# One-hots of edge columns laid out in pairs: two columns side by side, element by element

## The chip, the cores and the metric

The kernel runs on one core of a Trainium2 chip. The metric is the device time of one execution in microseconds (us); the profile is of one further execution, taken by the hardware profiler. The engines are TensorE (PE, with PEld for its weight loads), VectorE (DVE), ScalarE (ACT), GpSimd (POOL) and SyncE (SP), the last one a queue of DMAs.

## The reference

A graph of 3125 nodes with 128 features and 100000 edges goes through two residual blocks. The first adds up messages over the edges, the second is three relational convolutions with eight edge types; a layer norm without scale follows each.

```python
# block 0, with row, col = src, dst
h = x @ W_lin + b_lin
msg = h[col] + (edge_attr @ W_edge + b_edge)
u = relu(segment_sum(msg, row, 3125))
x = layernorm(x + u)

# block 1: three of these, relu behind the first two
def rgcn_conv(x, src, dst, etype, W, root, bias):
    seg = dst * 8 + etype
    sums = segment_sum(x[src], seg, 3125 * 8)
    cnt = segment_sum(ones, seg, 3125 * 8)
    h = (sums / maximum(cnt, 1)[:, None]).reshape(3125, 8, -1)
    return einsum('nrf,rfo->no', h, W) + x @ root + bias
x = layernorm(x + rgcn_conv_3(...))
```

## The kernel before, in words

The edges lie in a table of 128 partitions by 784 columns (COLS). The kernel first sorts them on the chip, and everything is steered by one-hots: VectorE compares an iota with a value per edge, and the 0/1 rows that come out are the operands of matmuls that count, look up and permute.

- **Rank** (up to 108 us) numbers the edges by window of `src`. POOL then scatters the edges' attributes to DRAM (`scatter`, L595), eight indirect DMAs a chunk, from staging buffers that ACT fills (`build_rows`, L637). There are four staging buffers; a build waits for the scatters of the chunk four before it.
- **Histogram** (L840 on TensorE, L1225 on VectorE): 49 groups of 16 columns (GC). For each group `pick_qf` (L1221) makes two one-hots with `pick_of` (L1217): `pick_q`, 16 x 100 elements per partition, and `pick_f`, 16 x 50. TensorE multiplies them column by column into counts (L843). Two buffers each.
- **Tables** (L1249 to L1354): starts of all cells.
- **Sort** (`sort_group` L921 on TensorE, `sort_picks` L1393 on VectorE, `rank_group` L671 on ACT): 51 steps of four blocks of four columns, software-pipelined: a step ranks group g and permutes group g - 2. VectorE runs in order. In block 0 it reads the last look-up of the group before (`take_looked`, L1369, waits for TensorE) and computes places (`place`, L1374); in every block it makes four one-hots `pick_hi` (L1405), each of which TensorE waits for before the two matmuls of a column (`permute`, L914); in block 1 it then makes `pick_lo` (L1410, 16 x 128) and, by `pick_ranked` (L1356), a copy of key bits and `pick_q` and `pick_f` of the next group; in blocks 2 and 3 half of `pick_d` each (`pick_dst`, L1360, 8 x 256). TensorE turns `pick_q` by a matmul with the identity (L885), looks the ranks up (L906), counts the column (L907) and adds to counts by `dst` and type (L910). ACT copies what TensorE's look-ups need from PSUM, and builds two chunks of scatter rows a group for the first 40 groups.
- **Gather** (L987 on TensorE, L1497 on VectorE): POOL gathers `x` rows for 101 chunks of eight tiles (L610); TensorE adds tiles by one-hots (L995). Between them run 250 steps for the second block: `pick_step` (L1483) makes the one-hot `sel_s` (L1485, 4 x 128) from `slot_lo`, which is F32, and TensorE turns it (L976).
- **Layers**: node sums, norm, and three times messages by type, store, gather and sum. Nothing of the change is in them.

The order of the work on an engine is that of the program; there is no scheduler.

A compare before has one value per column that is repeated along the elements, as in `values.unsqueeze(2).to_broadcast([P, GC, n])`.

Of the kernel before, what the change touches and what calls it, by code (L numbers as in the profile page):

```python
# [33 lines left out]
P = 128  # L34
# [13 lines left out]
def gnn_resnorm(nc, x, src, dst, edge_attr, edge_type, W_lin, b_lin, W_edge, b_edge, W1, root1, b1,  # L48
# [29 lines left out]
    BLK = 4  # L78
# [32 lines left out]
    with ctx:  # L111
# [83 lines left out]
        pick_f = [words(y_sb, at + par * GC * F1 // 2, GC * F1 // 2, F16).rearrange("p (c f) -> p c f", f=F1)  # L195
                  for par in range(2)]
        at += GC * F1
        pick_d = [words(y_sb, at + par * GC * P, GC * P, F16).rearrange("p (c d) -> p c d", d=2 * P)
                  for par in range(2)]
        at += 2 * GC * P  # L200
        block_j, block_r = words(y_sb, at, NS), words(y_sb, at + NS, NS)
        at += 2 * NS
        bits_st = words(y_sb, at, GC * KEYBITS, F16).rearrange("p (b c k) -> p b c k", b=2, k=KEYBITS)
        at += GC * KEYBITS
        assert at <= 2 * HALF
# [15 lines left out]
        sel_s = words(y_sb, at, BLK * P, F16).rearrange("p (b k m) -> p b k m", b=2, k=BLK)  # L221
# [16 lines left out]
        at += HI  # L238
        sel_t = words(y_sb, at, SPH * R).rearrange("p (s r) -> p s r", r=R)
# [9 lines left out]
        assert at <= SORT_AT + GC * (Q + F1 + 2 * P), at  # L249
# [23 lines left out]
        lo_f = take(2 * GC).rearrange("p (b c) -> p b c", b=2)  # L273
# [8 lines left out]
        pick_lo = take(GC * P, BF16).rearrange("p (b c m) -> p b c m", b=2, c=GC)  # L282
# [498 lines left out]
        def _(pe):  # L781
# [100 lines left out]
            def turn_q(n, par, c0):  # L882
                wait_used(pe, S["q_copied"], n)
                for c in range(4):
                    nc.tensor.transpose(QT[:, P * c:P * (c + 1)], pick_q[par][:, c0 + c, :], ident_h[:, :])  # L885
# [15 lines left out]
            def look_up(n, q, par, c0, i):  # L901
# [192 lines left out]
        def _(dve):  # L1094
# [119 lines left out]
            for par in range(2):  # L1214
                then(v.memset(pick_f[par][:, :, F:F1], 1.0))
# [421 lines left out]
```

## Time and profile before

| | |
|---|---|
| runs | 5283.87, 5284.67, 5290.28 us; median 5284.67 |
| profiled execution | 5296.44 us, its span 5294.7 us |
| busy share of the span | PE 79%, PEld 61%, DVE 69%, ACT 41%, POOL 50% |
| mean granted clock of TensorE | 0.872 of 2.4 GHz |
| indirect DMAs of POOL | 784 scatters, 808 gathers, 750 gathers in the layers |

A row of instructions names the line, the engine, the operation, what is written and read (out<-in), the shapes, the count, and then busy time in all and the mean of one; behind the bar stands the engine's idle time just before them and what ended it. A row of the timeline has start and duration in us; instructions of one line that follow each other are merged into one row with their count, and brackets hold the idle time before the first. The granted clock (PEclk) is TensorE's, as a share of 2.4 GHz; it has two levels, 1.2 and 2.4 GHz. "y_sb" and "mid" are two large SBUF tensors that hold most buffers at different times; "ps" is PSUM.

### The profile page before, as it was taken

How to read it: one execution, taken by the hardware profiler on the slowest of the kernel's cores; microseconds unless marked ns; L12 is line 12 of the kernel's file. 1: busy time of each engine (PE TensorE's matmuls, PEld its weight loads, DVE VectorE, ACT ScalarE, POOL GpSimd, SP SyncE). 2: the span in 40 equal slices, each digit the busy share in tenths (PEclk: the TensorE clock that was granted, in tenths of full speed). 3: DMA queues.
4: the chain of work that ended last, by engine and by line, in shares of the span. 5: the costliest groups of instructions: out<-in, count | busy, mean ns of one | idle time of the engine just before them, and what ended most of it. 6: DMA issues, size and time to landing. Idle time of an engine off the chain costs nothing.

```text
span 5294.7 us, 118295 instructions
## 1 busy us (share of the span) xinstructions
PE 4173.4 (79%) x30835; PEld 3240.1 (61%) x30836; DVE 3672.2 (69%) x8050; ACT 2158.7 (41%) x5004; POOL 2660.8 (50%) x2369
## 2 busy tenths in 40 slices
PE   3478888877888566666667888899988999988997
PEld 2445555555554455555454777776777777777776
DVE  8967777777777777777774566566566676566667
ACT  0014344444432111111113555576555576555575
POOL 3878788888700777777771000475000475000476
PEclk8557788888878778878886999999999999999999
DMA  1011111111100423223221455675455675455676
GB/s 40 28 44 37 40 40 40 40 41 39 32 0 0 104 74 77 74 73 77 74 74 10 145 171 170 180 208 162 135 171 172 184 208 168 131 172 172 183 208 182
DMA packets 672518, 553.38 MB, mean 105 GB/s; under 512 B 158723, under 2 KB 584885, under 8 KB 672462
## 3 DMA queue, kind: packets, MB, share of 16 engines
q0 software_dynamic: 111712, 277.47, 18.4%
q1 hardware_dynamic: 560750, 275.24, 17.9%
q8 instruction: 26, 0.43, 0.0%
q14 instruction: 30, 0.25, 0.0%
HBM read 307.55 MB, written 244.94 MB: 104 GB/s over the span
## 4 chain that ended last, share of the span: by engine, by line
PE 53%; issue 14%; POOL 14%; DVE 13%; DMA 4%; DVEq 1%; ACT 0%; POOLq 0%; SPq 0%; ACTq 0%
PE ps L799 24%; PE ps L796 23%; POOL y_sb L610 12%; DMA mid<-msgs,block_idx 4%; PE ps L1055 4%; DVE y_sb L1218 3%; DVE mid L1410 2%; DVE mid L1405 2%; POOL mid L622 2%; PE ps L894 1%; DVE mid L1379 1%; DVE mid L1371 1%; DVE y_sb L1245 0%; DVE mid L1583 0%; DMA y_sb<-in_x_dram,idx_st 0%
## 5 line engine op out<-in xcount | busy, mean ns | idle before, releaser
L796 PE MATMUL ps<-mid 128*128 128x128 f32 (+3 forms) x8452 | 1555.8, 320 | 333.0 <-DVE mid L1405 244.8
L634 ACT ACTIVATE mid<-ps 128x512 f32<-128x512 f16 (+4 forms) x2484 | 1084.8, 464 | 1400.2 <-PE ps L796 674.7
L622 POOL DMA_INDIRECT mid<-msgs,block_idx x750 | 715.4, 954 | 1748.7 <-DMA msgs<-mid 1501.3
L796 PEld LDWEIGHTS ps<-mid 128*128 128x128 f32 (+3 forms) x8452 | 919.8, 169 | 626.3 <-issue 298.7
L599 POOL DMA_INDIRECT slot_rows<-y_sb,row_st x784 | 1102.9, 1407 | 272.2 <-issue 230.2
L610 POOL DMA_INDIRECT y_sb<-in_x_dram,idx_st x808 | 824.9, 1021 | 528.2 <-ACT idx_st L634 279.3
L799 PE MATMUL ps<-y_sb,mid 128*128 x6552 | 945.8, 287 | 134.6 <-issue 132.7
L799 PEld LDWEIGHTS ps<-y_sb,mid 128*128 128x128 f32 x6552 | 793.9, 191 | 260.0 <-issue 213.7
L1583 DVE TENSOR_SCALAR mid<-iota,slot_lo,slot_w 128x128 f32<-128x128 f32 x2250 | 666.2, 379 | 311.8 <-PE ps L796 302.7
L799 PE MATMUL ps<-y_sb 128*128 128x193 f32 x1616 | 429.1, 421 | 280.3 <-DVE mid L1509 191.1
L634 ACT ACTIVATE y_sb<-ps 128x512 bf16<-128x512 f16 (+2 forms) x375 | 205.1, 554 | 1037.2 <-PE ps L976 888.2
L1574 DVE COPY mid<-ps 128x512 f32<-128x512 f32 x411 | 285.1, 694 | 483.1 <-PE ps L799 483.1
L799 PEld LDWEIGHTS ps<-mid 100*128 100x128 f32 (+2 forms) x1884 | 412.3, 236 | 319.8 <-ACT mid L634 110.0
L796 PE MATMUL ps<-y_sb 128*100 128x50 f16 (+2 forms) x3886 | 524.4, 259 | 56.9 <-DVE y_sb L1218 56.9
L799 PEld LDWEIGHTS ps<-y_sb 128*128 128x128 f32 x1616 | 351.4, 246 | 300.4 <-DVE mid L1509 223.4
L1566 DVE TENSOR_TENSOR mid<-iota_h,a_code 128x512 f16<-128x512 f16 x819 | 526.0, 685 | 0.0
L799 PE MATMUL ps<-mid 100*128 100x50 f32 (+2 forms) x1884 | 470.3, 346 | 58.7 <-DVEq L1286 48.9
L634 ACT ACTIVATE mid<-zeros,slot_w 128x128 f32<-128x128 f32 x750 | 371.1, 495 | 205.7 <-PE ps L796 164.8
L1509 DVE TENSOR_TENSOR mid<-mid,ps 128x193 f32 x808 | 286.9, 355 | 177.8 <-issue 43.5
L1405 DVE TENSOR_SCALAR mid<-iota_h,mid 128x1000 bf16<-128x1000 f16 x784 | 381.2, 549 | 0.0
L796 PEld LDWEIGHTS ps<-y_sb 128*128 128x128 f16 (+1 forms) x3886 | 309.5, 139 | 85.1 <-DVE y_sb L1218 64.4
L634 ACT ACTIVATE zeros<-iota,zeros 128x128 f32<-128x128 f32 x750 | 300.8, 401 | 106.0 <-DMA msgs<-mid 11.3
(242 smaller groups left out, 3670.7 us busy)
## 6 DMA issues: line engine op xcount, KB each, us to landing
msgs<-mid SPq DMA_DIRECT2D x819, 256.0 KB, 2.3
y_sb<-slot_rows SPq DMA_DIRECT2D x101, 268.0 KB
y_sb<-in_edge_attr_dram SPq DMA_DIRECT2D x54, 256.0 KB
y_sb<-in_x_dram,idx_st POOLq DMA_INDIRECT x808
slot_rows<-y_sb,row_st POOLq DMA_INDIRECT x784
mid<-msgs,block_idx POOLq DMA_INDIRECT x750, 3.7
y_sb<-in_edge_attr_dram SPq DMA_DIRECT2D x44, 224.0 KB
mid<-in_L_gnn_W_dram SPq DMA_DIRECT2D x3, 512.0 KB
```

What stands on the lines that cost most here:

```text
L599: nc.gpsimd.indirect_dma_start(out=slot_rows, out_offset=bass.IndirectOffsetOnAxis(ap=row_st[:, b, k:k + 1], axis=0), in_=stage[:, b, PAY ...
L610: nc.gpsimd.indirect_dma_start(out=slots[b][:, k, 0:D], out_offset=None, in_=x, in_offset=bass.IndirectOffsetOnAxis(ap=idx_st[:, b, k:k + ...
L622: nc.gpsimd.indirect_dma_start(out=rows[:, s % RB, :], out_offset=None, in_=msg_blocks, in_offset=bass.IndirectOffsetOnAxis(ap=block_idx[: ...
L634: return nc.scalar.activation(o, i, func, **kw)
L796: return nc.tensor.matmul(o, a, b, start=False, stop=False, skip_group_check=True)
L799: return nc.tensor.matmul(o, a, b, start=True, stop=True, skip_group_check=True)
L1055: t = nc.tensor.transpose(A_TRN[par][:, P * k:P * (k + 1)], a_sel[:, b, k, :], ident_h[:, :])
L1405: v.tensor_scalar(pick_hi[:, i, :], iota_h[:, 0:HI], hi_f[:, par, 4 * b + i:4 * b + i + 1], mult[:, ds(c, 1)], ALU.is_equal, ALU.mult).the ...
L1509: v.tensor_tensor(to, to, ps[:, (k // 2) % 2, SUM * (k % 2):SUM * (k % 2 + 1)], ALU.add).then_inc(S["tile_added"], 1)
L1566: v.tensor_tensor(a_sel[:, b, :, :], iota1_h[:, :].unsqueeze(1).to_broadcast([P, BLK, P]), a_code[:, ds(g * BLK, BLK)].unsqueeze(2).to_bro ...
L1574: v.tensor_copy(a_out[:, b, :], ps[:, 2 + b, :]).then_inc(S["a_taken_dve"], 1)
L1583: m = v.tensor_scalar(b_sel[:, b % 2, k, :], iota[:, 0:P], slot_lo[:, ds(s * BLK + k, 1)], slot_w[:, ds(s * BLK + k, 1)], ALU.is_equal, AL ...
```

## The change

Two neighbouring columns of a one-hot now lie side by side element by element: where a buffer was (column, element), it is (pair of columns, element, which of the two). The iota against which a value is compared is doubled in the same way (`iota2`: 0, 0, 1, 1, ...), and the two values of a pair are read as a run of two that repeats. So the innermost step of all three operands of the compare is one. This holds for `pick_q`, `pick_f`, `pick_d`, `pick_lo` and `sel_s`; for the last, the values come from a new 2-byte copy of `slot_lo` (`slot_lo2`), and `lo_f` becomes 2-byte too. TensorE and `take_looked` read one column with a step of two elements. The buffers keep their sizes; `iota2` is new (256 words), and `block_j`, `block_r` move behind the sort's buffers. The order of instructions on every engine stays as it was; VectorE gets two copies for `iota2` ahead of the histogram and one for `slot_lo2` ahead of the gather.

```diff
-        pick_q = [words(y_sb, at + par * GC * Q // 2, GC * Q // 2, F16).rearrange("p (c q) -> p c q", q=Q)
+        pick_q = [words(y_sb, at + par * GC * Q // 2, GC * Q // 2, F16).rearrange("p (c q t) -> p c q t", q=Q, t=2)
...
-        sel_s = words(y_sb, at, BLK * P, F16).rearrange("p (b k m) -> p b k m", b=2, k=BLK)
+        sel_s = words(y_sb, at, BLK * P, F16).rearrange("p (b k m t) -> p b k m t", b=2, m=P, t=2)
...
-        lo_f = take(2 * GC).rearrange("p (b c) -> p b c", b=2)
+        lo_f = take(GC, F16).rearrange("p (b c t) -> p b c t", b=2, t=2)
...
+        def column(picks, c):
+
+            return picks[:, c // 2, :, c % 2]
...
-                    m = add(ps[0:Q, 2, 0:F], pick_q[par][:, c, :], pick_f[par][:, c, 0:F])
+                    m = add(ps[0:Q, 2, 0:F], column(pick_q[par], c), column(pick_f[par], c)[:, 0:F])
...
-                    m = add(ps[:, q, 0:HI // 2], pick_lo[:, par, ci, :],
+                    m = add(ps[:, q, 0:HI // 2], pick_lo[:, par, ci // 2, :, ci % 2],
...
+            for odd in range(2):
+                then(v.tensor_copy(iota2[:, :, odd], iota_h[:, 0:2 * P]))
 
             def pick_of(o, values, n):
-                return v.tensor_tensor(o, iota_h[:, 0:n].unsqueeze(1).to_broadcast([P, GC, n]),
-                                       values.unsqueeze(2).to_broadcast([P, GC, n]), ALU.is_equal)
+
+                pairs = o.shape[1]
+                return v.tensor_tensor(o, iota2[:, 0:n, :].unsqueeze(1).to_broadcast([P, pairs, n, 2]),
+                                       values.unsqueeze(2).to_broadcast([P, pairs, n, 2]), ALU.is_equal)
+
+            def in_pairs(values):
+                return values.rearrange("p (c t) -> p c t", t=2)
...
-                m = v.tensor_tensor(pick_d[par][:, at:at + GC // 2, :],
-                                    iota_h[:, 0:2 * P].unsqueeze(1).to_broadcast([P, GC // 2, 2 * P]),
-                                    d_h[:, ds(g * GC + at, GC // 2)].unsqueeze(2).to_broadcast([P, GC // 2, 2 * P]),
-                                    ALU.is_equal)
+                m = pick_of(pick_d[par][:, at // 2:at // 2 + GC // 4, :, :],
+                            in_pairs(d_h[:, ds(g * GC + at, GC // 2)]), 2 * P)
...
-                v.tensor_tensor(looked[:, par, 4 * b:4 * b + 4, :], LOOKED[b % 2], pick_f[par][:, 4 * b:4 * b + 4, :],
+                v.tensor_tensor(looked[:, par, 4 * b:4 * b + 4, :].rearrange("p (c t) f -> p c t f", t=2),
+                                LOOKED[b % 2].rearrange("p (c t) f -> p c t f", t=2),
+                                pick_f[par][:, 2 * b:2 * b + 2, :, :].rearrange("p c f t -> p c t f"),
                                 ALU.mult).then_inc(S["mult_made"], 1)
...
-                v.tensor_copy(lo_f[:, par, :], pos_c[:, :]).then_inc(S["pos_step"], 1)
+                v.tensor_copy(lo_f[:, par, :, :], in_pairs(pos_c[:, :])).then_inc(S["pos_step"], 1)
...
-                        v.tensor_tensor(pick_lo[:, 1 - par, :, :], iota_h[:, 0:P].unsqueeze(1).to_broadcast([P, GC, P]),
-                                        lo_f[:, 1 - par, :].unsqueeze(2).to_broadcast([P, GC, P]), ALU.is_equal
-                                        ).then_inc(S["lo_picked"], 1)
+                        pick_of(pick_lo[:, 1 - par, :, :, :], lo_f[:, 1 - par, :, :], P).then_inc(S["lo_picked"], 1)
...
+            then(v.tensor_copy(slot_lo2, slot_j))
...
-                v.tensor_tensor(sel_s[:, par, :, :], iota_h[:, 0:P].unsqueeze(1).to_broadcast([P, BLK, P]),
-                                slot_lo[:, ds(s * BLK, BLK)].unsqueeze(2).to_broadcast([P, BLK, P]), ALU.is_equal)
+                pick_of(sel_s[:, par, :, :, :], in_pairs(slot_lo2[:, ds(s * BLK, BLK)]), P)
```

## Rows read from the trace of the kernel before

**Rows 1.** Windows by stage: length, busy of PE, PEld, DVE, ACT, POOL, PEclk, DMA, GB/s.

```profile
108.00:246.00 138.00, 77.45 (x784) 71.43 (x784) 137.46 (x112) 5.89 (x21) 121.23 (x56) 0.50 0.09 27
...
361.00:1703.00 1342.00, 1092.38 (x8776) 734.04 (x8776) 972.27 (x1595) 535.92 (x1612) 884.63 (x646) 0.79 0.11 32
...
1731.00:2880.00 1149.00, 733.74 (x4521) 580.13 (x4522) 846.66 (x2288) 185.76 (x452) 823.26 (x807) 0.79 0.30 72
```

**Rows 2.** Groups of VectorE's instructions by line and shape, whole span.

```profile
L1362 DVE TENSOR_TENSOR y_sb<-iota_h,mid 128x2048 f16<-128x2048 f16 x98 | 223.7, 2283 | 0.0
L1218 DVE TENSOR_TENSOR y_sb<-iota_h,mid 128x1600 f16<-128x1600 f16 x98 | 178.4, 1821 | 0.0
L1485 DVE TENSOR_TENSOR y_sb<-iota_h,slot_lo 128x512 f16<-128x512 f16 x250 | 173.5, 694 | 0.0
...
L1218 DVE TENSOR_TENSOR y_sb<-iota_h,mid 128x800 f16<-128x800 f16 x98 | 97.1, 991 | 0.0
...
L1172 DVE TENSOR_TENSOR y_sb<-y_sb 128x784 f16<-128x784 f16 x3 | 1.7, 563 | 0.0
...
L1240 DVE TENSOR_TENSOR mid<-mid 128x784 f32<-128x784 f32 x1 | 1.0, 976 | 0.0
```

**Rows 3.** Timeline of the histogram: ten compares, and the matmuls of one group.

```profile
199.66 13.28 DVE L1218 TENSOR_TENSOR y_sb<-iota_h,mid 128x800 f16<-128x800 f16 x10
...
200.72 1.58 PE L796 MATMUL ps<-y_sb 128*100 128x50 f16 x16 [1.05 <-DVE y_sb L1218]
```

**Rows 4.** L1410 by source (min/median/max ns, first and last start): nearly all; behind POOL's scatters.

```profile
L1410 DVE TENSOR_TENSOR mid<-iota_h,mid x48: 2271/2281/2289, 398.5 to 1683.3; 128x2048 bf16<-128x2048 f16 x48
...
L1410 DVE TENSOR_TENSOR mid<-iota_h,mid x9: 2284/2286/2287, 1463.8 to 1683.3; 128x2048 bf16<-128x2048 f16 x9
```

**Rows 5.** Timeline of VectorE in the sort: the starts of take_looked, two stretches.

```profile
733.71 0.36 DVE L1371 TENSOR_TENSOR mid<-ps,y_sb 128x204 f32<-128x204 f32 x1
...
738.41 0.37 DVE L1371 TENSOR_TENSOR mid<-ps,y_sb 128x204 f32<-128x204 f32 x1 [0.34 <-PE ps L799]
...
910.68 0.37 DVE L1371 TENSOR_TENSOR mid<-ps,y_sb 128x204 f32<-128x204 f32 x1 [0.28 <-PE ps L799]
...
919.08 0.37 DVE L1371 TENSOR_TENSOR mid<-ps,y_sb 128x204 f32<-128x204 f32 x1 [4.08 <-PE ps L799]
...
926.20 0.36 DVE L1371 TENSOR_TENSOR mid<-ps,y_sb 128x204 f32<-128x204 f32 x1
...
933.50 0.37 DVE L1371 TENSOR_TENSOR mid<-ps,y_sb 128x204 f32<-128x204 f32 x1 [2.94 <-PE ps L799]
...
938.21 0.37 DVE L1371 TENSOR_TENSOR mid<-ps,y_sb 128x204 f32<-128x204 f32 x1 [0.34 <-PE ps L799]
```

**Rows 6.** TensorE in the same group: timeline, then a window as in rows 1.

```profile
913.71 1.01 PE L796 MATMUL ps<-mid 128*128 128x500 bf16 x2 [2.42 <-DVE mid L1405]
...
919.96 0.60 PE L796 MATMUL ps<-mid 128*128 128x500 bf16 x2 [0.33 <-DVE mid L1405]
...
927.06 0.72 PE L796 MATMUL ps<-mid 128*128 128x500 bf16 x2 [2.72 <-DVE mid L1405]
...
927.00:933.00 6.00, 5.94 (x31) 4.02 (x32) 3.56 (x5) 1.70 (x5) 4.78 (x5) 0.53 0.06 17
```

**Rows 7.** POOL: scatters of 480 to 1440 us, all gathers, then single ones (timeline).

```profile
L599 POOL DMA_INDIRECT slot_rows<-y_sb,row_st x567 | 780.9, 1377 | 180.9 <-issue 165.3 <-ACT row_st L634 15.3 <-ACT y_sb L634 0.3
...
L610 POOL DMA_INDIRECT y_sb<-in_x_dram,idx_st x808 | 824.9, 1021 | 528.2 <-ACT idx_st L634 279.3 <-issue 248.9
...
919.24 0.97 POOL L599 DMA_INDIRECT slot_rows<-y_sb,row_st  x1 [0.30 <-issue]
...
922.01 5.11 POOL L599 DMA_INDIRECT slot_rows<-y_sb,row_st  x1 [0.30 <-issue]
```

**Rows 8.** TensorE's matmuls that stream strided one-hots, 480 to 1440 us.

```profile
L796 PE MATMUL ps<-y_sb 128*128 128x100 f16 x1132 | 158.4, 227 | 0.0
L796 PE MATMUL ps<-y_sb 128*100 128x50 f16 x566 | 117.4, 207 | 0.0
```

More of the change, by code:

```diff
@@ L191, in gnn_resnorm @@
         assert COLS * KEYBITS // 2 <= SORT_AT
[L192 removed]
+        pick_q = [words(y_sb, at + par * GC * Q // 2, GC * Q // 2, F16).rearrange("p (c q t) -> p c q t", q=Q, t=2)
                   for par in range(2)]
         at += GC * Q
[L195 removed]
+        pick_f = [words(y_sb, at + par * GC * F1 // 2, GC * F1 // 2, F16).rearrange("p (c f t) -> p c f t", f=F1, t=2)
                   for par in range(2)]
         at += GC * F1
[L198 removed]
+        pick_d = [words(y_sb, at + par * GC * P, GC * P, F16).rearrange("p (c d t) -> p c d t", d=2 * P, t=2)
                   for par in range(2)]
         at += 2 * GC * P
[L201 to L202 removed]
         bits_st = words(y_sb, at, GC * KEYBITS, F16).rearrange("p (b c k) -> p b c k", b=2, k=KEYBITS)
         at += GC * KEYBITS
[L205 removed]
+        pairs_at = 2 * HALF - 2 * P
+        block_j, block_r = words(y_sb, pairs_at - 2 * NS, NS), words(y_sb, pairs_at - NS, NS)
+        iota2 = words(y_sb, pairs_at, 2 * P, F16).rearrange("p (d t) -> p d t", t=2)
+        assert at <= pairs_at - 2 * NS
         at = 2 * HALF
@@ L238, in gnn_resnorm @@
         at += HI
+        slot_lo2 = words(y_sb, at, HI // 2, F16)
+        at += HI // 2
         sel_t = words(y_sb, at, SPH * R).rearrange("p (s r) -> p s r", r=R)
@@ L248, in gnn_resnorm @@
         at += NB * P
-        assert at <= SORT_AT + GC * (Q + F1 + 2 * P), at
+        assert at <= pairs_at - 2 * NS, at
         MID = 18816
@@ L281, in gnn_resnorm @@
         sort_at = at
-        pick_lo = take(GC * P, BF16).rearrange("p (b c m) -> p b c m", b=2, c=GC)
+        pick_lo = take(GC * P, BF16).rearrange("p (b c m t) -> p b c m t", b=2, m=P, t=2)
         pick_hi = take(4 * HI // 2, BF16).rearrange("p (b m) -> p b m", b=4)
@@ L884, in turn_q @@
                 for c in range(4):
-                    nc.tensor.transpose(QT[:, P * c:P * (c + 1)], pick_q[par][:, c0 + c, :], ident_h[:, :])
+                    nc.tensor.transpose(QT[:, P * c:P * (c + 1)], column(pick_q[par], c0 + c), ident_h[:, :])
                 for c in range(4):
@@ L906, in look_up @@
                 whole(LOOKED[q][:, i, 0:F], pick_qT[:, q, P * i:P * (i + 1)], table[:, i % 2, :])
-                add(ps[0:Q, 2, 0:F], pick_q[par][:, c0 + i, :], pick_f[par][:, c0 + i, 0:F]
+                add(ps[0:Q, 2, 0:F], column(pick_q[par], c0 + i), column(pick_f[par], c0 + i)[:, 0:F]
                     ).then_inc(S["column_counted"], 1)
                 for odd in range(2):
-                    m = add(ps[:, 3, P * odd:P * odd + Q], pick_d[par][:, c0 + i, P * odd:P * (odd + 1)],
-                            pick_q[par][:, c0 + i, :])
+                    m = add(ps[:, 3, P * odd:P * odd + Q], column(pick_d[par], c0 + i)[:, P * odd:P * (odd + 1)],
+                            column(pick_q[par], c0 + i))
                 return m
@@ L1214, in _ @@
             for par in range(2):
-                then(v.memset(pick_f[par][:, :, F:F1], 1.0))
+                then(v.memset(pick_f[par][:, :, F:F1, :], 1.0))
+            for odd in range(2):
+                then(v.tensor_copy(iota2[:, :, odd], iota_h[:, 0:2 * P]))
             def pick_of(o, values, n):
-                return v.tensor_tensor(o, iota_h[:, 0:n].unsqueeze(1).to_broadcast([P, GC, n]),
-                                       values.unsqueeze(2).to_broadcast([P, GC, n]), ALU.is_equal)
+                pairs = o.shape[1]
[3 more added lines that the diff above has]
+                return values.rearrange("p (c t) -> p c t", t=2)
             def pick_qf(g, par, done):
-                pick_of(pick_q[par], q_h[:, ds(g * GC, GC)], Q)
-                pick_of(pick_f[par][:, :, 0:F], f_h[:, ds(g * GC, GC)], F).then_inc(S[done], 1)
+                pick_of(pick_q[par], in_pairs(q_h[:, ds(g * GC, GC)]), Q)
+                pick_of(pick_f[par][:, :, 0:F, :], in_pairs(f_h[:, ds(g * GC, GC)]), F).then_inc(S[done], 1)
             def pick_hist(g, par, n):
```

2 lines of the change are left out of this document (1 added, 1 removed).

## The prediction

> **What bounds the kernel now.** Read the stages first [rows 1]: 138 us of histogram, 1342 us of sort and 1149 us of gather hold every instruction that the change touches; the layers behind them hold none. Then ask in each stage which engine is waited for.
>
> In the histogram VectorE is never idle: ten compares fill 13.28 us, so a group (one compare for q, one for f) takes 2.66 us, and TensorE's 16 matmuls of a group take 1.58 us and then wait 1.05 us for the next group [rows 3]. VectorE is the bound.
>
> In the sort a group takes (1683.3 - 398.5) / 47 = 27.3 us [rows 4]. VectorE and TensorE pass it to and fro. The start of `take_looked` (L1371) marks the four blocks of a group: 910.68, 919.08, 926.20, 933.50, 938.21 [rows 5], so 8.40, 7.12, 7.30 and 4.71 us. The 8.40 hold `place`, in which TensorE waits 2.42 us. The 7.12 hold four `pick_hi`, then `pick_lo`, `pick_q`, `pick_f`: here VectorE runs without a gap (the row at 926.20 has no idle time before it) and TensorE waits 2.72 us at 927.06 [rows 6]. The 7.30 behind it hold no more work than the 4.71; but behind that wait the granted clock was 0.53 [rows 6], mostly its 1.2 GHz level; two matmuls of 500 columns behind a long wait take 1.01 us (913.71), behind a short one 0.60 (919.96). Where the clock stayed up, the same block took 738.41 - 733.71 = 4.70 us [rows 5]. So the VectorE stretch costs twice: as a wait, and as a slow block behind it.
>
> POOL's scatters run beside the sort. One takes 0.97 us when nothing is in its way, plus 0.30 us of issue, but 5.11 us when it meets `pick_lo`, `pick_q` and `pick_f` [rows 7]; the mean is 1.377 + 180.9/567 = 1.70 us, 27.1 us for the 16 of a group. That is the sort's own pace, yet POOL doesn't set it: after its last scatter the groups still take (1683.3 - 1463.8) / 8 = 27.4 us [rows 4]. In the gather stage POOL does set the pace: 808 gathers at 1.021 + 0.30 us are 1067 of the 1149 us [rows 1, 7].
>
> **The change, part by part.** Every changed compare is a tensor_tensor on VectorE. From the two sizes of L1218, an element costs (1821 - 991) / 800 = 1.04 ns and the instruction 161 ns [rows 2]. L1172 is also a tensor_tensor with 2-byte operands, and there all three step by one: 784 elements in 563 ns, so (563 - 161) / 784 = 0.51 ns [rows 2]. The old compares differ from it in one thing, that one value is repeated along the innermost step; the pairs take that away (and for L1485 the 4-byte `slot_lo` too). I take the L1172 price for all of them: q 1821 to 982, f 991 to 571, d 2283 and lo 2281 [rows 4] to about 1212, s 694 to 424 ns. The bounds are that and no change at all.
>
> Histogram: 0.84 + 0.42 = 1.26 us less VectorE time per group leaves 2.66 - 1.26 = 1.40. TensorE at its present clock of 0.50 [rows 1] needs 1.58, at the 2.4 GHz level about half. I take 1.48 between them: 49 x 1.18 = **58 us** saved, ends 53 (1.58) and 62 (1.40).
>
> Sort: the second block loses 0.84 + 0.42 + 1.07 = 2.33 us and stands at 4.8, just over the 4.7 at which TensorE's own chain would hold it. TensorE's wait at 927.06 falls from 2.72 to about 0.4, no more than the 0.33 at 919.96, behind which the matmuls are at the short duration [rows 6]. If the clock stays up here too, the third block gives back up to 2.6 us; I take 2.0, because a few groups have the higher clock already. The d compares lie under TensorE's blocks and count for nothing on this path, and `place` stays as it is. That is 27.3 - 2.33 - 2.0 = 23.0 us per group. Late next is POOL: without obstruction 16 x 1.27 = 20.3 us; the rest, 6.5 us, is time in which VectorE's instructions held it up. If that halves with the compares, POOL needs 23.6 us, if it falls faster, 22. The staging buffers hold four chunks of eight scatters, so a small shortfall is absorbed at first. I take 23.4 us: 47 x 3.9 = **185 us**, ends 47 x 2.3 = 110 (clock stays low) and 47 x 4.9 = 230 (all of the slow block, and POOL out of the way).
>
> Gather: the compare of a step is off the path, but it holds up POOL. All obstruction there is 808 x (1.021 - 0.97) = 41 us, if an unobstructed gather takes what such a scatter does [rows 7]. L1485 shrinks by 40% [rows 2]; I take half of the 41, since both the meetings and their length shrink: **20 us**, ends 5 and 40. The other VectorE work of this stage is covered by POOL.
>
> Added: two copies for `iota2` and one for `slot_lo2`, each with its wait and on the path, each below the 1 us that 800 elements of a compare take: **2 us** lost. `take_looked` reads `pick_f` with a step of two; its other input is in PSUM and 4 bytes wide, so I give it nothing; its cover is the slack of a block, 0.34 us [rows 5], four times a group. TensorE now reads the one-hots with a step of two elements, both as weights and as moving operand. The trace has no such operand. Its bounds are nothing and a halved read rate (second rival below); I take nothing, because f32 operands, whose elements lie as far apart, are read throughout the kernel. Buffers and semaphores are as before, and no instruction changes its place in any queue.
>
> Sum: 58 + 185 + 20 - 2 = 261 us. The profiled execution took 5296.4 us, which gives 5035; the median of the runs lies 11.8 us lower, so **5025 us** rounded.
>
> **Rivals.** *Clock stays low.* TensorE still waits at `place`, and its third block stays slow: 58 + 110 + 5 - 2 = 171, so 5114 us. For it: TensorE's longest wait stays, and the clock was low for most of the six us behind 927.06. Against: behind a wait of 0.33 us the matmuls kept the short duration [rows 6].
>
> *TensorE pays for the step of two.* It is the case on the other side. In 960 us of the sort, 35 groups, the matmuls that stream the strided one-hots are busy 158.4 + 117.4 = 276 us [rows 8], 7.8 us per group. Doubled and unhidden they cost 7.8 where the compares give 4.3, so a group grows by 3.5 us; the histogram becomes bound by TensorE at 2 x 1.58 = 3.2 us per group instead of 2.66. Together 47 x 3.5 + 49 x 0.5 - 20 = 169 us more: 5454 us. It decides against the change from about 1.55 times the present matmul time. Against it: 4-byte operands are fed at the same distance.
>
> *The repeated pair is no full gain.* The value operand of the new compare reads one 4-byte pair over and over; if each such read stalls, a third of the saving might be left and the clock would stay low: 47 x 0.8 + 49 x 0.4 + 7 - 2 = 62, so 5223 us. Against it: the old compares also read one value over and over and cost 1.04 ns an element, as L1240 does, whose operands all move on: (976 - 161) / 784 = 1.04 ns [rows 2].
> The Trainium skill (Vector Engine (DVE) Microarchitecture Reference, section 5.2) says that a port runs at full rate only while its elements come in runs of at least two adjacent 4-byte words, and gives 1.73 ns in place of 1.05 where one source hops on every element. Applied to a pair per step that is an estimated 0.87 ns per element, about a third of the saving. By that rule the time would be near this rival's; the row of L1240 against L1218 doesn't support it for a source that stays where it is.
>
> *It does nothing:* the compares keep their price for a reason that the rows don't show. Then the two microseconds remain: about 5287 us.
>
> **How the numbers follow.** Forecast, clock up, 0.68; clock low 0.13; partial gain 0.07; TensorE slowed 0.06; nothing 0.06. The measured differences of this kernel can be told from no change at about 0.2%, or 11 us. Faster takes the first three and a little of TensorE's milder degrees: 0.89; same 0.06; slower 0.05. The best ends add up to 62 + 230 + 40 - 2 = 330 us, 4955; I stop at 4970, since they are not likely together. Upward the range takes in the clock rival, to 5125. What lies outside is the other three cases, 0.19.
>
> **What would show it.** Right: L1218's two forms near 0.98 and 0.57 us and the d and lo compares near 1.21; a period of `pick_lo` near 23.4 us; TensorE's second long wait per group gone and its granted clock in the sort well over the present 0.79 [rows 1]; scatters of five us gone; the gather's mean gather near 1.0 us; the layers unchanged. Wrong: compares at their old durations, or longer matmuls and weight loads at equal clock in the lines that read the one-hots, or two waits of over 2 us per group as before, or POOL's scatters with ACT waiting for them through the sort.

## The result, and the profile of the changed kernel

| | before | change |
|---|---|---|
| runs, us | 5283.87 to 5298.49 (four), median 5287.48 | 5016.53 to 5024.16 (four), median 5019.8 |
| ratio | | 0.9491, 95% interval 0.9474 to 0.9507 |
| profiled execution, its span, us | 5296.44, 5294.7 | 5020.19, 5018.4 |
| mean granted clock | 0.872 | 0.904 |

The change is 5.1% faster; 5025 us had been forecast. Of all runs reported below one lies far from the others of its kernel (16655.71 us, with the walked histogram) and is left out of its median. The order of the work is the same, the lines have moved: all changed compares are now one helper's (L1229), `take_looked` is L1383, `place` begins at L1393, `pick_hi` is L1419, the scatters are L606 and the gathers L617.

VectorE's groups by line and shape answer to [rows 2] and [rows 4]:

```profile
L1229 DVE TENSOR_TENSOR y_sb<-y_sb,mid 128x2048 f16<-128x2048 f16 x98 | 118.6, 1211 | 0.0
L1229 DVE TENSOR_TENSOR y_sb<-y_sb 128x512 f16<-128x512 f16 x250 | 107.4, 430 | 0.0
L1229 DVE TENSOR_TENSOR y_sb<-y_sb,mid 128x1600 f16<-128x1600 f16 x98 | 96.7, 987 | 9.4 <-PE ps L803 9.4
L1229 DVE TENSOR_TENSOR mid<-y_sb,mid 128x2048 bf16<-128x2048 f16 x49 | 59.5, 1214 | 0.0
L1229 DVE TENSOR_TENSOR y_sb<-y_sb,mid 128x800 f16<-128x800 f16 x98 | 55.4, 566 | 0.0
```

From the two sizes of q and f, an element now costs (987 - 566) / 800 = 0.53 ns, half of what it did. All five compares pay the new price.

The windows by stage (columns as in [rows 1]; the histogram, the sort, the gather) show where the clock rose:

```profile
108.00:189.00 81.00, 71.98 (x775) 69.04 (x776) 71.56 (x101) 5.05 (x18) 66.03 (x50) 0.50 0.14 41
...
312.00:1480.00 1168.00, 995.82 (x8830) 665.97 (x8830) 780.01 (x1632) 535.60 (x1612) 746.57 (x647) 0.87 0.13 37
1484.00:2529.00 1045.00, 654.10 (x4341) 518.75 (x4342) 751.91 (x2146) 159.53 (x350) 792.62 (x808) 0.84 0.33 80
```

In the sort TensorE has 0.87 of its clock instead of 0.79, in the histogram 0.50 as before. The stages are 138 to 81, 1342 to 1168 and 1149 to 1045 us long, but the borders of these windows are not cut at the same events. By events: the histogram's first compare began at 108.26 us and its last matmuls at 237.64 before; now these are 108.58 and 188.43, which saves **49.5 us**. The gathers ran from 1727.7 to 2802.7 and now run from 1484.1 to 2527.6, which saves **31.5**. The sort, from the end of the tables (361.3 and 311.9 us) to the slots that steer the gathers (1723.0 and 1479.5), took 1362 and takes 1168, which saves **194**. These are 275 of the 276.2 us between the two profiled executions; the layers gave the rest.

The compare that makes `pick_lo`, by source, marks the groups of the sort, over the whole of it, while scatters run, and behind the last scatter (which started at 1260.1 us):

```profile
L1229 DVE TENSOR_TENSOR mid<-y_sb,mid x49: 1208/1214/1220, 348.7 to 1457.4; 128x2048 bf16<-128x2048 f16 x49
...
L1229 DVE TENSOR_TENSOR mid<-y_sb,mid x33: 1208/1211/1219, 490.1 to 1237.7; 128x2048 bf16<-128x2048 f16 x33
...
L1229 DVE TENSOR_TENSOR mid<-y_sb,mid x9: 1211/1216/1220, 1261.6 to 1439.0; 128x2048 bf16<-128x2048 f16 x9
```

A group takes (1237.7 - 490.1) / 32 = 23.4 us while scatters run and (1439.0 - 1261.6) / 8 = 22.2 us behind them. The very last interval (1439.0 to 1457.4) is left out: the sort runs dry in it, and it is short in every kernel, before too (17.2 us). Before, a group took 27.2 us while scatters ran and 27.4 behind them [rows 4].

The timeline of one group, `take_looked` on VectorE and the `pick_hi` matmuls that waited on TensorE (start, duration; answers to [rows 5] and [rows 6]):

```profile
806.00 0.37 DVE L1383 TENSOR_TENSOR mid<-ps,y_sb 128x204 f32<-128x204 f32 x1 [1.29 <-PE ps L806]
...
808.97 1.02 PE L803 MATMUL ps<-mid 128*128 128x500 bf16 x2 [2.41 <-DVE mid L1419]
...
815.71 0.37 DVE L1383 TENSOR_TENSOR mid<-ps,y_sb 128x204 f32<-128x204 f32 x1 [5.45 <-PE ps L806]
...
821.33 0.37 DVE L1383 TENSOR_TENSOR mid<-ps,y_sb 128x204 f32<-128x204 f32 x1 [0.65 <-PE ps L806]
822.20 0.60 PE L803 MATMUL ps<-mid 128*128 128x500 bf16 x2 [0.33 <-DVE mid L1419]
...
826.05 0.37 DVE L1383 TENSOR_TENSOR mid<-ps,y_sb 128x204 f32<-128x204 f32 x1 [1.27 <-PE ps L806]
826.93 0.60 PE L803 MATMUL ps<-mid 128*128 128x500 bf16 x2 [0.33 <-DVE mid L1419]
...
830.78 0.37 DVE L1383 TENSOR_TENSOR mid<-ps,y_sb 128x204 f32<-128x204 f32 x1 [1.42 <-PE ps L806]
...
833.62 0.60 PE L803 MATMUL ps<-mid 128*128 128x500 bf16 x2 [2.23 <-DVE mid L1419]
...
837.52 0.37 DVE L1383 TENSOR_TENSOR mid<-ps,y_sb 128x204 f32<-128x204 f32 x1 [2.39 <-PE ps L806]
```

One long wait of TensorE per group is left, that of `place` (2.41 us); the other one, 2.72 us in [rows 6], is now 0.33, and the block behind it takes 826.05 - 821.33 = 4.72 us where it took 7.30. VectorE now waits there a little (0.65 us at 821.33, where 926.20 in [rows 5] had no idle time). The last two rows show a side of it that was not foreseen: behind some of the waits of `place` the clock now stays up, and that block takes 6.74 us instead of 9.71. The windows behind the two waits (columns as in [rows 1]) show granted clocks of 0.50 and 1.00:

```profile
808.90:815.70 6.80, 6.73 (x39) 4.66 (x40) 1.36 (x4) 1.92 (x6) 5.28 (x6) 0.50 0.22 67
833.60:837.50 3.90, 3.88 (x40) 2.59 (x41) 1.53 (x3) 1.83 (x6) 2.99 (x4) 1.00 0.36 108
```

POOL's scatters in the sort, all scatters by source, and the gathers (answers to [rows 7]):

```profile
L606 POOL DMA_INDIRECT slot_rows<-y_sb,row_st x519 | 602.6, 1161 | 158.2 <-issue 151.2 <-ACT y_sb L641 7.0
...
L606 POOL DMA_INDIRECT slot_rows<-y_sb,row_st x784: 963/971/3526, 100.7 to 1260.1; - x196
...
L617 POOL DMA_INDIRECT y_sb<-in_x_dram,idx_st x808 | 792.6, 981 | 475.2 <-issue 249.9 <-ACT idx_st L641 225.2
```

The mean scatter between 480 and 1240 us fell from 1.38 to 1.16 us, the longest of all is 3.53 us, and sixteen of them with their issue, (602.6 + 158.2) / 519 x 16 = 23.5 us, are just a group's length. In these 760 us POOL waited 7.0 us for ACT, and ACT not at all for scatters.

TensorE between 480 and 1440 us, its two matmuls that stream strided one-hots ([rows 8]) and one that reads none:

```profile
L803 PE MATMUL ps<-y_sb 128*128 128x100 f16 x1324 | 176.2, 217 | 0.0
L803 PE MATMUL ps<-y_sb 128*100 128x50 f16 x662 | 132.3, 200 | 0.0
...
L806 PE MATMUL ps<-mid 100*128 100x50 f32 x1324 | 245.5, 270 | 0.0
```

The two are 3 to 4% shorter than before, with the higher clock; the third, which was 287 ns, is 6% shorter. Since the clock differs, these rows alone don't exclude a small cost of the step of two; the first experiment below compares at nearly the old clock.

### The profile page after: what moved, and what is told of

It is laid out like the page before. It is cut to its first block, busy times and chain, and to the rows that moved or that the text cites. A ratio compares the mean times of both kernels' runs of the same rounds, so it can differ in the third digit from the quotient of the medians.

```text
span 5018.4 us, 118298 instructions
## 1 busy us (share of the span) xinstructions
PE 4026.0 (80%) x30835; PEld 3143.1 (63%) x30836; DVE 3343.5 (67%) x8053; ACT 2157.8 (43%) x5004; POOL 2442.9 (49%) x2369
## 4 chain that ended last, share of the span: by engine, by line
PE 55%; POOL 15%; issue 14%; DVE 10%; DMA 4%; DVEq 1%; ACT 0%; POOLq 0%; SPq 0%; ACTq 0%
PE ps L806 25%; PE ps L803 23%; POOL y_sb L617 13%; DMA mid<-msgs,block_idx 4%; PE ps L1062 4%; POOL mid L629 2%; DVE mid L1419 2%; DVE y_sb L1229 1%; DVE mid L1393 1%; PE ps L901 1%; DVE mid L1229 1%; DVE mid L1383 1%; DMA y_sb<-in_x_dram,idx_st 0%; DVE y_sb L1259 0%; PE ps L1028 0%
## 5 line engine op out<-in xcount | busy, mean ns | idle before, releaser
L803 PE MATMUL ps<-mid 128*128 128x128 f32 (+3 forms) x8452 | 1493.2, 311 | 251.6 <-DVE mid L1419 160.0
L606 POOL DMA_INDIRECT slot_rows<-y_sb,row_st x784 | 916.1, 1169 | 269.4 <-issue 229.5
L617 POOL DMA_INDIRECT y_sb<-in_x_dram,idx_st x808 | 792.6, 981 | 475.2 <-issue 249.9
L806 PE MATMUL ps<-y_sb 128*128 128x193 f32 x1616 | 413.1, 409 | 293.0 <-DVE mid L1521 188.2
L806 PEld LDWEIGHTS ps<-mid 100*128 100x128 f32 (+2 forms) x1884 | 369.7, 216 | 301.7 <-ACT mid L641 108.7
L806 PEld LDWEIGHTS ps<-y_sb 128*128 128x128 f32 x1616 | 335.1, 236 | 314.9 <-DVE mid L1521 238.8
L803 PE MATMUL ps<-y_sb 128*100 128x50 f16 (+2 forms) x3886 | 494.9, 250 | 12.5 <-DVE y_sb L1229 12.5
L806 PE MATMUL ps<-mid 100*128 100x50 f32 (+2 forms) x1884 | 446.9, 331 | 59.0 <-DVEq L1300 48.6
L1419 DVE TENSOR_SCALAR mid<-iota_h,mid 128x1000 bf16<-128x1000 f16 x784 | 384.1, 551 | 0.8 <-PE ps L803 0.8
L1383 DVE TENSOR_TENSOR mid<-ps,y_sb 128x204 f32<-128x204 f32 x196 | 72.3, 369 | 378.3 <-PE ps L806 378.3
```

The source lines that it names most:

```text
L606: nc.gpsimd.indirect_dma_start(out=slot_rows, out_offset=bass.IndirectOffsetOnAxis(ap=row_st[:, b, k:k + 1], axis=0), in_=stage[:, b, PAY ...
L617: nc.gpsimd.indirect_dma_start(out=slots[b][:, k, 0:D], out_offset=None, in_=x, in_offset=bass.IndirectOffsetOnAxis(ap=idx_st[:, b, k:k + ...
L803: return nc.tensor.matmul(o, a, b, start=False, stop=False, skip_group_check=True)
L806: return nc.tensor.matmul(o, a, b, start=True, stop=True, skip_group_check=True)
L1419: v.tensor_scalar(pick_hi[:, i, :], iota_h[:, 0:HI], hi_f[:, par, 4 * b + i:4 * b + i + 1], mult[:, ds(c, 1)], ALU.is_equal, ALU.mult).the ...
```

## The experiments

Ten runs, each timed beside runs of the kernel before on the same chip. A difference from the change is that of the two medians; by the ratios it comes out within 7 us of that.

**Is it the layout, or the innermost step?** The changed layout is kept, but the compare goes through a pair's columns one after the other, so that the value is again repeated along the innermost step and the output has a step of two. (This compare is called `pick_walk` in the experiments below.)

```diff
-                return v.tensor_tensor(o, iota2[:, 0:n, :].unsqueeze(1).to_broadcast([P, pairs, n, 2]),
-                                       values.unsqueeze(2).to_broadcast([P, pairs, n, 2]), ALU.is_equal)
+                return v.tensor_tensor(o.rearrange("p c n t -> p c t n"),
+                                       iota_h[:, 0:n].unsqueeze(1).unsqueeze(1).to_broadcast([P, pairs, 2, n]),
+                                       values.unsqueeze(3).to_broadcast([P, pairs, 2, n]), ALU.is_equal)
```

> The change's layout, but every compare walks one column at a time, so its output steps by two and its value is repeated singly. Theory (the price falls because the innermost step is one in all operands, and TensorE reads with a step of two for nothing): compares back at 1.82, 0.99, 2.28 and 0.69 us, TensorE's matmuls as before, 5285 to 5295 us. Rival 1 (TensorE pays for the step of two, and the gain of the compares hides it): clearly over 5300, with longer matmuls or weight loads at equal clock. Rival 2 (the layout is not what makes the compares cheap, 2-byte iota and values in one tensor are): near 5020.

Measured: 5327.72 us, ratio 1.0062 (1.0039 to 1.0086). Its compares, by line and shape:

```profile
L1229 DVE TENSOR_TENSOR y_sb<-iota_h,mid 128x2048 f16<-128x2048 f16 x98 | 238.8, 2438 | 0.0
L1229 DVE TENSOR_TENSOR y_sb<-iota_h,mid 128x1600 f16<-128x1600 f16 x98 | 189.7, 1936 | 0.0
L1229 DVE TENSOR_TENSOR y_sb<-iota_h,y_sb 128x512 f16<-128x512 f16 x250 | 183.4, 734 | 0.0
...
L1229 DVE TENSOR_TENSOR mid<-iota_h,mid 128x2048 bf16<-128x2048 f16 x49 | 120.1, 2451 | 0.0
L1229 DVE TENSOR_TENSOR y_sb<-iota_h,mid 128x800 f16<-128x800 f16 x98 | 104.5, 1066 | 0.0
```

The whole gain is gone, so it came from the compares and not from the layout. The compares are 6 to 8% dearer than those of before (2438 for 2283, 1936 for 1821, 1066 for 991), since they now write with a step of two; that is enough for a kernel slightly slower than before, and than the 5285 to 5295 us expected. TensorE, at nearly the clock of before (0.868), shows the strided matmuls between 480 and 1440 us at the old length [rows 8] within 2.5%:

```profile
L803 PE MATMUL ps<-y_sb 128*128 128x100 f16 x1098 | 157.5, 232 | 0.0
L803 PE MATMUL ps<-y_sb 128*100 128x50 f16 x549 | 116.3, 212 | 0.0
```

The granted clock of this stretch is 0.79 where it was 0.81, and the 13x128 matmuls, which read no pairs, grew as much (248 to 254 ns). So the time above 5300 us is not TensorE paying for the step of two.

**The compare on the path.** Only `pick_lo` back to its old price, by a 4-byte value:

```diff
-        lo_f = take(GC, F16).rearrange("p (b c t) -> p b c t", b=2, t=2)
+        lo_f = take(2 * GC).rearrange("p (b c t) -> p b c t", b=2, t=2)
```

> The change with lo_f kept 4 bytes wide, so that one operand of the pick_lo compare is not 2-byte. Theory: that compare alone returns from 1.21 to 2.28 us; it lies on the path of block 1, so TensorE's second wait grows from 0.36 to about 1.4 us and each of 47 groups by at least 1.07: 5070 us if TensorE's clock stays up, up to 5160 if the clock falls as it did before. Rival (POOL's scatters set the sort's pace and the compares count only by obstructing them): under 5040, since 16 scatters of a group meet only a microsecond more.

Measured: 5066.49 us, ratio 0.9573 (0.9554 to 0.9593). The group by line and shape:

```profile
L1229 DVE TENSOR_TENSOR mid<-y_sb,mid 128x2048 bf16<-128x2048 f16 x49 | 111.6, 2278 | 0.0
```

One 4-byte operand takes the whole of the halving away, and 1.06 us more a group, 52 us over 49 groups, cost 47 us, about one for one. The granted clock of the sort (480 to 1240 us) stayed up, 0.91 (0.88 in the change): the compares of the second block still leave TensorE only a short wait.

**The compares beside the path.** Only `pick_d` by `pick_walk`, the rest as changed:

```diff
-                m = pick_of(pick_d[par][:, at // 2:at // 2 + GC // 4, :, :],
+                m = pick_walk(pick_d[par][:, at // 2:at // 2 + GC // 4, :, :],
```

> The change with pick_d alone compared one column at a time, 1.21 back to 2.28 us, 98 of them. Theory: they are covered by TensorE's blocks 2 and 3, where VectorE waits 1.3 us for TensorE, so 0 to 10 us over the change: 5020 to 5030. Rival (POOL's obstruction sets the pace): the scatters meet 2.1 us more of compares a group, about 1.3 us of it lost, 5020 + 47 x 1.3 = 5080.

Measured: 5125.39 us, ratio 0.9694 (0.967 to 0.9718). These are 105 us more than the change, more than either the expected 0 to 10 us or the rival's 60, or 2.1 us for each of 49 groups, in which the two compares are 2 x 1.23 us longer (2445 ns each; 0.32 us of it are the walk's own). That is nearly one for one, as with `pick_lo`, for compares that TensorE doesn't wait for. The waits of ACT, of TensorE and the scatters between 480 and 1240 us say through whom:

```profile
ACT y_sb L641 <- DMA slot_rows<-y_sb,row_st: 119.1, 29, 5.6
```

```profile
PE ps L806 <- ACT mid L641: 59.6, 28, 3.6
```

```profile
L606 POOL DMA_INDIRECT slot_rows<-y_sb,row_st x462 | 620.4, 1343 | 140.7 <-issue 140.7
```

ACT waits 119 us for scatters to free a staging buffer (29 times, up to 5.6 us), and TensorE then waits 59.6 us (28 times) for ACT's copies. Neither row exists in the same views of the change. POOL never waits for ACT. The scatters are 1343 ns instead of 1161. `pick_lo` by source gives the groups with scatters and behind them:

```profile
L1229 DVE TENSOR_TENSOR mid<-y_sb,mid x34: 1203/1211/1220, 495.1 to 1362.4; 128x2048 bf16<-128x2048 f16 x34
...
L1229 DVE TENSOR_TENSOR mid<-y_sb,mid x8: 1215/1216/1222, 1384.9 to 1538.6; 128x2048 bf16<-128x2048 f16 x8
```

867.3 / 33 = 26.3 us while POOL scatters, 153.7 / 7 = 22.0 behind: without scatters the longer compares cost nothing. Nor do they lengthen the blocks that they run in, which would be the other way for them to cost time: by the starts of `take_looked` (480 us to the last scatter) blocks 2 and 3 take 4.72 and 4.77 us on average, 4.72 and 4.80 in the change. The block of `place` took the whole loss, 11.61 us for 8.83.

**The gather.** Only `sel_s` by `pick_walk`:

```diff
-                pick_of(sel_s[:, par, :, :, :], in_pairs(slot_lo2[:, ds(s * BLK, BLK)]), P)
+                pick_walk(sel_s[:, par, :, :, :], in_pairs(slot_lo2[:, ds(s * BLK, BLK)]), P)
```

> The change with sel_s alone compared one column at a time, 0.43 back to 0.69 us, 250 of them. Theory: POOL sets the gather's pace and only this compare's obstruction of it went, so the mean gather returns from 0.98 to about 1.02 us and the gather's 31 us come back: 5050. Rival (the gather gained from VectorE's path to TensorE): the same time, but with the mean gather still near 0.98 and idle time before gathers. Rival (the gain came from later arrival elsewhere): 5020 to 5030.

Measured: 5043.06 us, ratio 0.9539 (0.9519 to 0.9558), 23 us more than the change. The gathers of the whole span:

```profile
L617 POOL DMA_INDIRECT y_sb<-in_x_dram,idx_st x808 | 826.3, 1023 | 457.7 <-issue 244.1 <-ACT idx_st L641 213.6
```

1023 ns for 981, times 808, are 34 us: nearly the mean of before [rows 7]. The gathers run from 1472.8 to 2548.1 us, 1075.3 us as before (1075.0). That the whole run lost less is due to a sort that ended 11 us sooner in this execution, which nothing in the edit asks for. The gather's gain, too, is POOL that is held up less.

**The histogram alone.** Only its compares by `pick_walk`:

```diff
-                pick_of(pick_q[par], in_pairs(q_h[:, ds(g * GC, GC)]), Q)
+                pick = pick_walk if done == "hist_picked" else pick_of
+                pick(pick_q[par], in_pairs(q_h[:, ds(g * GC, GC)]), Q)
...
```

> The change with the histogram's compares alone walked one column at a time; the sort's stay in pairs. Theory: the histogram returns from 79.7 to 129 us and nothing else moves: 5069 us. Rival (its gain is partly given back in the tables or the sort by late scatter rows): 5030 to 5060, with ACT waiting longer for scatters.

Measured: 5078.08 us, ratio 0.9614 (0.9576 to 0.9653), 58 us more than the change. TensorE's timeline gives the length of a group:

```profile
218.17 1.58 PE L803 MATMUL ps<-y_sb 128*100 128x50 f16 x16 [1.21 <-DVE y_sb L1235]
...
220.95 1.58 PE L803 MATMUL ps<-y_sb 128*100 128x50 f16 x16 [1.21 <-DVE y_sb L1235]
```

220.95 - 218.17 = 2.78 us against the 1.63 of the change, so 56 us of the difference lie in the histogram, and 49 x (2.78 - 2.66) = 6 of these are the walk's own. That leaves 50, what the events above give (49.5). The rest is within the interval of this run.

**Is the clock worth what it was priced at?** The kernel before, with matmuls of zeros that keep TensorE busy through its long wait ahead of the slow block, and none of the change:

```diff
+        zeros_h = zeros[:, 0:256].bitcast(F16)
...
+            def fill(bank, n):
+                for _ in range(n):
+                    add(ps[:, bank, :], zeros_h[:, 0:P], zeros_h)
...
+                    if b in (2,) and placed and ranked:
+                        fill(0, 8)
```

> The kernel before, with eight matmuls that add zeros put into TensorE's wait ahead of block 2 (2.7 us); compares as before. Theory (a part of the sort's gain is TensorE's clock, which falls in that wait): the block behind the wait goes from 6.6 to about 4.8 us on average, 47 x 1.8 = 85 us less: 5200. Rival (the clock is not what makes that block long): 5287 or more.

Measured: 5277.42 us, ratio 0.9984 (0.9963 to 1.0006). The expected 5200 us did not come. The third block did fall, from a mean of 6.6 to 4.7 us between its two `take_looked` (1.9; the prediction had 2.0); but the interval around `place` grew from 8.6 to 10.6. ACT's waits between 480 and 1240 us, and the groups with scatters and behind them:

```profile
ACT y_sb L635 <- DMA slot_rows<-y_sb,row_st: 83.6, 24, 5.2
```

```profile
L1417 DVE TENSOR_TENSOR mid<-iota_h,mid x36: 2271/2280/2286, 500.3 to 1451.9; 128x2048 bf16<-128x2048 f16 x36
...
L1417 DVE TENSOR_TENSOR mid<-iota_h,mid x8: 2282/2284/2286, 1476.6 to 1643.0; 128x2048 bf16<-128x2048 f16 x8
```

27.2 us a group with scatters, as before; 166.4 / 7 = 23.8 behind them. (Behind the last scatter ACT builds no rows either; without fillers that makes no difference, 27.4.) So the path had become free for a group of about 24 us, and POOL held it at 27.2, again by way of ACT, for which TensorE now waits 31.8 us in 21 times where it did not before. The kernel before stood under two limits at nearly the same height. (The profiled execution took 5259.45 us, among the lowest of ten; the groups behind the last scatter are what it gained.)

**The same at the other wait, on the changed kernel.** `if b in (0,)` instead, so that the clock stays up through `place`.

> The change, with the same eight matmuls of zeros in the wait that stays, TensorE's wait for place ahead of block 0 (2.4 us). Theory: the interval that holds place goes from 8.7 to about 6.9 us, 47 x 1.8 = 85 us less: 4935. Rival (the clock falls anyway, or POOL becomes the bound, whose 16 scatters need about 16 x 1.47 = 23.4 us a group): 5000 to 5030.

Measured: 5021.61 us, ratio 0.9513 (0.9481 to 0.9546): nothing gained, as the rival had it. ACT's waits, and the groups:

```profile
ACT y_sb L642 <- DMA slot_rows<-y_sb,row_st: 97.7, 31, 5.6
```

```profile
L1236 DVE TENSOR_TENSOR mid<-y_sb,mid x34: 1205/1212/1220, 482.2 to 1252.3; 128x2048 bf16<-128x2048 f16 x34
...
L1236 DVE TENSOR_TENSOR mid<-y_sb,mid x8: 1216/1219/1220, 1273.4 to 1419.6; 128x2048 bf16<-128x2048 f16 x8
```

23.3 us with scatters, 146.2 / 7 = 20.9 behind; TensorE waits 40.2 us for ACT. The changed kernel, too, stands under both limits at once.

**Are the two limits really two?** The kernel before with `pick_d` alone in pairs (POOL relieved, the path not), and the same with the fillers of block 2 (both):

```diff
-                m = v.tensor_tensor(pick_d[par][:, at:at + GC // 2, :],
...
+                m = v.tensor_tensor(pick_d[par][:, at // 2:at // 2 + pairs, :, :],
+                                    iota2[:, :, :].unsqueeze(1).to_broadcast([P, pairs, 2 * P, 2]),
...
```

> The kernel before, with the d compares alone in pairs (98 x 2283 falls to about 98 x 1212 ns). Theory (VectorE's and TensorE's round sets the pace at 27.2 us a group before, and POOL's scatters stand right under it): the d compares lie beside TensorE's blocks, so shortening them alone frees POOL, mean scatter from 1.41 to about 1.27 us, and gives nothing or little: 5270 to 5288 us. Rival (POOL set the pace before, or the d compares are on the path): the 105 us that the d compares alone cost in the changed kernel come back here, 5185 us.

> The kernel before, with the d compares alone in pairs and eight matmuls of zeros ahead of block 2 (as in the run with the fillers alone, which gave 5277 us). Theory (what the fillers gained was given back because POOL was at its limit): with POOL relieved by some 2 us a group the group falls from 26.9 to about 25 us, the interval behind block 3 from 10.4 to about 8.6, and ACT's waits for scatters shrink; 5180 to 5200 us, more than the two edits alone together. Rival (something else gave the gain back): 5265 to 5277 us, with the interval behind block 3 at 10.4.

Measured: 5284.14 us, ratio 0.999 (0.9975 to 1.0004) for `pick_d` alone; 5188.44 us, ratio 0.9822 (0.9796 to 0.9848) for both. With `pick_d` alone POOL's scatters between 480 and 1240 us are shorter, and POOL waits 64 us for ACT:

```profile
L600 POOL DMA_INDIRECT slot_rows<-y_sb,row_st x452 | 562.1, 1244 | 200.7 <-issue 136.4 <-ACT row_st L635 63.4 <-ACT y_sb L635 0.9
```

With both, by source of `pick_lo`, with scatters and behind them:

```profile
L1421 DVE TENSOR_TENSOR mid<-iota_h,mid x36: 2272/2278/2287, 479.1 to 1357.6; 128x2048 bf16<-128x2048 f16 x36
...
L1421 DVE TENSOR_TENSOR mid<-iota_h,mid x9: 2280/2283/2287, 1383.6 to 1573.2; 128x2048 bf16<-128x2048 f16 x9
```

878.5 / 35 = 25.1 us instead of 27.2 (behind them 189.6 / 8 = 23.7). Two edits that give nothing (0.999 and 0.998) give 1.8% together. That settles it: the path and POOL each set a pace, and a gain needs both.

All kernels beside each other (with scatters: between 480 and about the last scatter; behind them: without the sort's last, short interval; waits in 480 to 1240 us):

| kernel | group with scatters, us | behind them, us | ACT waits for scatters, us | POOL waits for ACT, us | ratio |
|---|---|---|---|---|---|
| before | 27.2 | 27.4 | none | 11.6 | 1 |
| before, fillers | 27.2 | 23.8 | 83.6 | 0.6 | 0.998 |
| before, `pick_d` in pairs | 27.0 | 27.9 | none | 64.3 | 0.999 |
| before, both | 25.1 | 23.7 | none | 12.9 | 0.982 |
| change | 23.4 | 22.2 | none | 7.0 | 0.949 |
| change, `pick_d` walked | 26.3 | 22.0 | 119.1 | none | 0.969 |
| change, fillers at `place` | 23.3 | 20.9 | 97.7 | none | 0.951 |

Read it by the two columns of waits: where ACT waits for scatters, POOL sets the pace; where POOL waits for ACT, the path does; where neither waits much, they are level. The column behind the scatters need not be exactly the path's pace while they run: the block of `place` is shorter there even in the change (7.9 us for 8.8 on average), where ACT never waits for a scatter. How much of that is ACT's building of rows and how much the clock was not separated.

**Can the histogram have the higher clock?** The changed kernel with one matmul of zeros behind each group:

```diff
                 m.then_inc(S["hist_used"], 1)
+                whole(ps[:, 4, :], zeros_h[:, 0:P], zeros_h)
```

> The changed kernel with one matmul of zeros of 512 columns behind each group of the histogram, into a bank of PSUM that nothing else uses there. If TensorE's 1.2 GHz level is what holds the histogram at 1.63 us a group and the extra columns raise the clock: VectorE's 1.435 us of compares a group and a hand-over become the bound, 1.45 to 1.5 us, the stage about 72 instead of 79.7 us, 5012 us. If the clock stays low: 1.49 + 0.43 us a group, the stage about 94 us, 5035 us.

Measured: 5029.27 us, ratio 0.951 (0.949 to 0.9529), between the two. The window of the histogram (columns as in [rows 1]), and two rows of its timeline:

```profile
108.00:194.00 86.00, 83.65 (x806) 76.16 (x807) 72.27 (x100) 5.05 (x18) 71.07 (x50) 0.50 0.13 38
```

```profile
150.62 0.60 PE L807 MATMUL ps<-zeros 128*128 128x512 f16 x1
...
151.02 1.55 PE L804 MATMUL ps<-y_sb 128*100 128x50 f16 x16
```

TensorE is busy for 83.65 of 86 us and its clock is 0.50 all the same. A group takes 1.77 us (the fillers are at 150.62 and 152.39), 0.14 more than without fillers; the rest of the 0.60 probably falls into the hand-over. This filler doesn't lift the histogram from the low clock, so the price of that clock there was not measured by taking it away.

## Why the prediction was right, and where it wasn't

**Price of the compares: right.** Forecast 982, 571, 1212, 1212 and 424 ns, measured 987, 566, 1211, 1214 and 430. The row of L1172, a 2-byte tensor_tensor with all steps of one, carried it. The rival of the *partial gain* is out: a value pair that is read over and over costs no more than one that moves on. (L1240, which the prediction held against that rival, could not decide it: its operands have 4 bytes, and the run with a 4-byte value shows that this alone gives the old price.) The rule that stood beside it (the Trainium skill, Vector Engine (DVE) Microarchitecture Reference, section 5.2) would have asked for an estimated 0.87 ns an element; the measurement of 0.53 decides against applying it to a pair that stays where it is. Another page fits both the change and the run with the 4-byte value: the Trainium skill, VectorE: DVE Perf Modes, section "The perf-mode tier table", gives tensor_tensor a doubled rate at 2 bytes and the single one at 4; with one of three operands at 4 bytes this kernel took 2278 ns, the single rate.

**Histogram: 58 forecast, 49.5 measured; below the lower end of 53.** The failing step is "TensorE at its present clock of 0.50 needs 1.58", and the 1.48 taken between that and VectorE's 1.40. The clock didn't rise (0.50), and neither end had the hand-over. The timeline shows both engines nearly full and handing to each other every two groups:

```profile
151.07 2.87 DVE L1229 TENSOR_TENSOR y_sb<-y_sb,mid 128x1600 f16<-128x1600 f16 x4 [0.40 <-PE ps L803]
...
152.60 2.97 PE L803 MATMUL ps<-y_sb 128*100 128x50 f16 x32 [0.30 <-DVE y_sb L1229]
```

TensorE: 2.97 + 0.30 = 3.27 us for two groups, 1.63 for one. VectorE: 2.87 + 0.40, the same. Neither is the bound alone any more.

**Sort: 185 forecast, 194 measured, and both of its parts nearly as priced.** The wait: between 480 us and the last scatter the second block fell from a mean of 7.16 to 4.99 us (2.2; forecast 2.33 of shorter VectorE work). The clock: the third fell from 6.59 to 4.72 (1.9; forecast 2.0). The *clock stays low* rival is out: behind 0.33 us of wait the matmuls keep the short duration. The forecast of 23.4 us a group for the 47 groups was right to the tenth while scatters ran; the extra came from the groups behind the last scatter, 22.2 us for 27.4. (47 x 3.9 is 183; the prediction has 185.)

**"The d compares lie under TensorE's blocks and count for nothing on this path": true of the path, wrong as a price.** In the kernel before, they alone give nothing (0.999). Taken out of the change, they cost 105 us. The prediction saw POOL as "late next" at 23.6 us "if that halves with the compares", but put nothing on the d compares for it. They are the larger part of what relieves POOL: without them POOL needs 26.3 us, and over half of the sort's gain is lost (105 of 194 us, of which up to 16 are the walk's own price). The sort's term came out right because all compares changed together. The Trainium skill (SBUF — State Buffer, section "SBUF: two separate sides") says that a VectorE instruction with two inputs in SBUF and a GpSimd instruction that reads SBUF exclude each other for the whole of an instruction. This case's traces agree in that it is the length of the compares that counts: the mean scatter goes 1383, 1244 and 1161 ns as first `pick_d` and then all compares are halved, and the longest, 5.83 us before, is 3.53. A scatter can be held up by more than one of them: the one of 5.11 us [rows 7] lasts through the rest of `pick_lo`, `pick_q` and `pick_f`, which follow each other without a gap. No run shows which of a scatter's accesses is held up.

**"POOL doesn't set the pace" in the kernel before: half right.** The evidence was sound (27.4 us a group behind the last scatter as well), but it shows only that the path alone would hold about 27.4. That POOL alone would hold 27.2 too, it can't show. The run with fillers does.

**Gather: 20 forecast, 31.5 measured, inside 5 to 40.** Nearly all of it is the shorter gather, 808 x (1021 - 981) ns = 32 us. Half of the obstruction had been taken as the gain; it was about three quarters.

**Added work: 2 us forecast.** The histogram's first compare starts 0.3 us later than before; the tables behind it take the same. `take_looked` keeps its 0.37 us with the strided `pick_f`.

**TensorE pays for the step of two: out.** Shown at nearly the old clock by the first experiment; the rows of the change, at a higher clock, agree.

**The sum was right to 5 us partly by luck.** In the profiled executions the histogram gave 8.5 less, the sort 9 and the gather 11.5 more, the added work cost next to nothing and the layers gave 1: 276 us instead of 261, a miss of 15. Some 11 of these went again in the last step of the sum: the prediction took off 11.8 us because the profiled execution of the kernel before lay that far above the median, but that of the change lies only 0.4 us above its own.

## What to carry to other kernels

A one-hot compare of 2-byte data took about half its time here once two columns were interleaved so that the repeated value became a run of two, and TensorE read one column with a step of two at no cost seen here. When two engines share the same pace, neither waits much for the other in the trace: ask what each would take alone (behind the last scatter, or with one of them relieved) before calling a compare free, since shortening work off the path can decide whether the path's gain is kept. Price a stage that hands over between two engines with its hand-over (here 0.3 to 0.4 us every two groups), not by the longer engine's busy time.

## What the hardware showed beyond that

- Writing with a step of two at the single rate is dearer: 2438 for 2283 ns and 1936 for 1821, so (2438 - 1066) / 1248 = 1.10 ns an element where it was 1.04.
- TensorE busy for 83.65 of 86 us with 50-column matmuls and fillers stayed at 0.50 of its clock.
- Behind waits of nearly the same length the clock fell or not: 1.02 us for two matmuls behind 2.41 us of `place`, 0.60 behind 2.23 one group later. What decides it was not looked into.
- A POOL scatter's duration is a gauge of VectorE: 0.97 us when nothing is in its way, 5.83 at most before and 3.53 after, for the same scatters.
